# Normalising the first attention's outputs and the next batch's tokens on ScalarE, adding them on GpSimd, with VectorE's statistics in pieces of four tiles

## The chip, the cores and the metric

One Trainium2 chip, eight cores that all run the same program on the same tokens; only the last stages differ, where each core keeps its own tile of queries. The metric is the device time of the slowest core, in microseconds. TensorE multiplies, VectorE, ScalarE and GpSimd work elementwise and reduce, SyncE issues the DMAs. Each engine runs its instructions in order and waits on semaphores.

## What is computed

Four blocks with a residual each, x + norm(block(norm(x))). The first, a causal attention with 16 heads over 4 batches of 1024 tokens of 128 features, takes two thirds of the time, and the change lies in it alone:

```python
x = x + _layernorm(_L0_attn_ref(_layernorm(x, axis=-1), wq, wk, wv, wo), axis=-1)

def _L0_attn_ref(x, wq, wk, wv, wo):          # x (4, 1024, 128), 16 heads of 64
    q, k, v = ...                             # projections, heads split
    q = apply_rotary_emb(q, cos, sin); k = apply_rotary_emb(k, cos, sin)
    scores = jnp.where(causal, q @ k.T * 64 ** -0.5, -inf)
    out = softmax(scores) @ v
    return out.reshape(batch, seq_len, 1024) @ wo.T

def _layernorm(x, axis=-1, eps=1e-05):
    m = jnp.mean(x, axis=axis, keepdims=True)
    v = jnp.var(x, axis=axis, keepdims=True)
    return (x - m) / jnp.sqrt(v + eps)
```

A gated feed-forward block, a second attention and a mixture of experts follow.

## The kernel before

**Tiling.** Tokens lie in 32 tiles of 128 (eight per batch) in `x_all`. Heads are worked on in pairs, so the attention is a loop over 32 pairs, `g` from 0 to 31, eight per batch (`PAIRS`), written out on every engine as `for g in range(ALL)`. The engines run ahead of one another by fixed amounts: while the scores of pair g are weighed, the maxima of pair g + 2 are taken and pair g + 3 is projected.

**A pair.** TensorE (`pair`) computes scores by key tile and query chunk (L537), weighs values with the exponentials (L563), sums keys (L577), projects queries and keys (L473) and computes scores once more for the row maxima, in nine *visits* (L494). ScalarE (`pair`) takes the exponentials (L1020), and between them copies what is named in the code (L961). GpSimd adds the exponentials of the key tiles (`add_keys`, L1233 and L1239, which waits for ScalarE's copy of the sums before), subtracts neighbouring keys (`key_differences`, L1216) and computes the low parts (`key_low_parts`, L1222). VectorE reduces the visits (L1465), turns queries and keys by the rope (`turn`: multiply, shuffle, add; L1361 and L1429), computes the low query parts (`query_low_parts`, L1361 `ops<-area,ops`, once per pair) and scales the outputs (`scale_out`, L1361 `area<-area`).

**The order on VectorE** in a pair is: rope stages of pair g + 2 with visits 5 to 8 of pair g + 1 between them, visit 0 of pair g + 2, the low query parts, visits 1 to 4, `scale_out(g - 1)`, then the first two rope multiplies of pair g + 3. Visits 0, 1 and 3 use a score bank, 2 and 4 the bank pair `ms`, which also holds the projections and visit 5.

**Normalisation in the loop.** Pairs with `half_out` (g = 10, 11, 18, 19, 26, 27) finish a half of the previous batch's attention output: TensorE projects it (`project_out`, L596) at the end of pairs 9, 10, 17, 18, 25 and 26, ScalarE drains it into `y`, and VectorE takes the statistics (L1372, L1376, epsilon in L1378) after the low query parts, and normalises (L1513) and adds (L1361 `x_all<-x_all,y`) after `scale_out`. Pairs with `next_tokens` (g = 4, 12, 20) normalise the next batch's tokens in the same two places (L1386); TensorE transposes them in the pair after (L464). The inverse roots come from GpSimd (L1209), between its key tiles 5 and 6.

Of the kernel before, what the change touches and what calls it, by code (L numbers as in the profile page):

```python
# [22 lines left out]
ACT = mybir.ActivationFunctionType  # L23
# [114 lines left out]
def block_program(nc, x_in, early, masks, late, rope, wl0, wffn, wmoe, out):  # L138
    with ExitStack() as ctx:
# [3 lines left out]
        def sem(name):  # L143
            return ctx.enter_context(nc.semaphore(name))
# [135 lines left out]
        consts_done, ops_prepared = sem("consts_done"), sem("ops_prepared")  # L280

        var_ready, rstd_ready, xn_ready = sem("var_ready"), sem("rstd_ready"), sem("xn_ready")

        full_dve, full_act = sem("full_dve"), sem("full_act")
        bank_free, first_free, max_free = [sem("bank0_free"), sem("bank1_free")], sem("first_free"), sem("max_free")
# [4 lines left out]
        exps, weighed, added = sem("exps"), sem("weighed"), sem("added")  # L290
        av_full, av_free, sums_ready, summed = sem("av_full"), sem("av_free"), sem("sums_ready"), sem("summed")
        inv_ready, scaled, attended = sem("inv_ready"), sem("scaled"), sem("attended")
        out_drained = sem("out_drained")

        ms_dve, ms_act, ms_free, sg_ready = sem("ms_dve"), sem("ms_act"), sem("ms_free"), sem("sg_ready")

# [22 lines left out]
        def batch_of(g):  # L319
            return g // PAIRS  # L320
# [638 lines left out]
        def _(act):  # L959
            def copy(dst, src):  # L960
                return nc.scalar.activation(dst, src, ACT.Copy)  # L961

            full = Tally(full_act)

            def high_part(g, n):

                act.wait_ge(rope_done, CHUNKS * (2 * g + n + 1))
                copy((QH[g % 3], KH[g % 2])[n], (qs, ks)[n]).then_inc(hi_done, 1)
# [28 lines left out]

            def drain_out(b, half):
                act.wait_ge(full_act, full.next())
                if b > 0:  # L1000
                    act.wait_ge(attended, 2 * (b - 1) + half + 1)
                copy(y[:, 4 * half:4 * half + 4, :].rearrange("p n d -> p (n d)"), half1[0]).then_inc(out_drained, 1)

            def drain_av(g, c):
                act.wait_ge(av_full, 2 * g + c + 1)
# [17 lines left out]
            def pair(g):  # L1023
                for kt, c in UNITS:
                    exponentials(g, kt, c)
                    if (kt, c) == (0, 0) and g > 0:
                        drain_av(g - 1, 1)
                    if (kt, c) == (0, 0) and g > PAIRS and g % PAIRS in (2, 3):
                        drain_out(batch_of(g) - 1, g % PAIRS - 2)
                    if (kt, c) == (1, 0) and g > 0:  # L1030
                        drain_sums(g - 1)
                    if (kt, c) == (1, 0) and g + 2 < ALL:
                        high_part(g + 2, 0)
                    if (kt, c) == (3, 0) and g % PAIRS == PAIRS - 3 and batch_of(g) + 1 < B:
                        drain_x(batch_of(g) + 1)
                    if (kt, c) == (3, 0) and g + 2 < ALL:
                        high_part(g + 2, 1)
                    if (kt, c) == (4, 1):
                        drain_av(g, 0)
                    if (kt, c) == (VALUES_AT + 1, 1) and g + 1 < ALL:  # L1040
                        values(g + 1)
                        minus_maxima(g + 1)
                    if (kt, c) == (7, 1) and g + 2 < ALL:
                        high_differences(g + 2)
# [158 lines left out]
        def _(pool):  # L1203
# [3 lines left out]
            def inverse_roots(n=TILES):  # L1207
                pool.wait_ge(var_ready, var_done.next())
                nc.gpsimd.tensor_tensor(rstd[:, 0:n], var[:, 0:n], neghalf[:].broadcast_to([P, n]), ALU.pow).then_inc(rstd_ready, 1)  # L1209

            def key_differences(g):

                pool.wait_ge(qlo_done, g + 1)
                pool.wait_ge(rope_done, 2 * CHUNKS * (g + 1))
                nc.gpsimd.tensor_copy(dk[:, 0:P], ks[:, 0:P])
                nc.gpsimd.tensor_tensor(dk[:, P:T], ks[:, P:T], ks[:, 0:T - P], ALU.subtract).then_inc(dk_done, 1)  # L1216

            def key_low_parts(g):

                pool.wait_ge(dk_done, g + 1)  # L1220
                pool.wait_ge(dhi_done, g + 1)
                nc.gpsimd.tensor_tensor(DL[g % 2], dk, DH[g % 2].bitcast(F32), ALU.subtract).then_inc(klo_done, 1)  # L1222
# [35 lines left out]
            for g in range(2):  # L1258
                key_differences(g)
                key_low_parts(g)  # L1260
            for g in range(ALL):
                for kt in range(1, TILES):
                    if kt == 6 and (g > PAIRS and g % PAIRS in (2, 3) or g % PAIRS == PAIRS - 4 and batch_of(g) + 1 < B):

                        inverse_roots()
                    if kt == 6 and g + 2 < ALL:
                        key_differences(g + 2)
                    for h in range(2):
                        add_keys(g, kt, h)
                if g + 2 < ALL:  # L1270
                    key_low_parts(g + 2)


            for _ in range(5):
# [79 lines left out]
        def _(dve):  # L1354
# [146 lines left out]
                last.then_inc(attended, 1)  # L1501
                dve.wait_ge(attended, 2 * b + half + 1)

            def drained_moments(b, half):

                dve.wait_ge(out_drained, 2 * b + half + 1)
                moments(4, lambda i: y[:, 4 * half + i, :])

            def add_drained(b, half):
                dve.wait_ge(rstd_ready, rstd_done.next())  # L1510
                for i in range(4):
                    tile = y[:, 4 * half + i, :]
                    last = nc.vector.tensor_scalar(tile, tile, mv[:, i, 0:1], rstd[:, i:i + 1], ALU.subtract, ALU.mult)  # L1513
                settle(last)
                first = b * TILES + 4 * half
                x = x_all[:, first:first + 4, :]
                tt(x, x, y[:, 4 * half:4 * half + 4, :], ALU.add).then_inc(attended, 1)
                dve.wait_ge(attended, 2 * b + half + 1)

            def batch_tokens(b, known=False):  # L1520
                normalise(TILES, lambda i: x_all[:, b * TILES + i, :], lambda i: y[:, i, :], normal, known)
# [15 lines left out]
            for g in range(ALL):  # L1537
                half_out = g > PAIRS and g % PAIRS in (2, 3)
                next_tokens = g % PAIRS == PAIRS - 4 and batch_of(g) + 1 < B
                turn(g + 2, (1, 0), (2, 0))  # L1540
                visits(g + 1, 5)
                turn(g + 2, (1, 1), (2, 1), (0, 2), (1, 2))
                visits(g + 1, 6)
                turn(g + 2, (2, 2), (0, 3), (1, 3))
                visits(g + 1, 7)
                turn(g + 2, (2, 3))
                if g > 0:
                    invert_sums(g - 1)
                visits(g + 1, 8)
                visits(g + 2, 0)  # L1550
                if g + 2 < ALL:
                    query_low_parts(g + 2)
                if half_out:
                    drained_moments(batch_of(g) - 1, g % PAIRS - 2)
                if next_tokens:
                    moments(TILES, lambda i: x_all[:, (batch_of(g) + 1) * TILES + i, :])
                visits(g + 2, 1, 2, 3, 4)
                if g > 0:
                    scale_out(g - 1)
                if half_out:  # L1560
                    add_drained(batch_of(g) - 1, g % PAIRS - 2)
                if next_tokens:
                    batch_tokens(batch_of(g) + 1, known=True)
                turn(g + 3, (0, 0), (0, 1))


# [347 lines left out]
```

## Time and profile before

| | |
|---|---|
| time, median of 3 runs | 1582.91 us (1582.47 to 1584.33) |
| time of the profiled execution | 1577.37 us |
| its span (slowest core) | 1575.5 us (cores 1569.4 to 1575.5) |
| TensorE busy, 10568 matmuls | 1361.4 us |
| VectorE busy, 1936 instructions | 1144.2 us |
| ScalarE busy, 924 instructions | 663.1 us |
| GpSimd busy, 717 instructions | 939.8 us |
| mean granted TensorE clock | 0.938 to 0.940 on all cores |

The profile is of one execution, on its slowest core. Times in rows are microseconds from the start of its span. The clock is given as a share of 2.4 GHz, so 0.5 is the lower level, 1.2 GHz. In a row of the timeline the first number is the start and the second the length, the brackets at its end hold the idle time ahead of it and what ended that; several like instructions in a row stand as one, with their count. Duration of a VectorE or GpSimd instruction includes what it waits for once it has been issued.

### The profile page before, as it was taken

The numbers are of one execution on the slowest core, as the hardware profiler recorded it, in microseconds if no ns is written. First come the engines' busy times: TensorE is split into PE (matmuls) and PEld (weight loads), VectorE is DVE, ScalarE is ACT, GpSimd is POOL, SyncE is SP. The second block draws the span as 40 slices with busy tenths as digits, with TensorE's granted clock in tenths as the row PEclk, the third lists the DMA queues.
The fourth block names the chain that finished last, engine by engine and source line by source line (L and its number), as shares of the span: only waits on it lengthen the run. The fifth ranks groups of instructions, "written<-read, shape, count | busy, mean of one in ns | idle before, by whom it ended". The sixth has DMA issues, their size and how long they took to land.

```text
span 1575.5 us, 27832 instructions; the slowest of 8 cores (1569.4 to 1575.5 us)
## 1 busy us (share of the span) xinstructions
PE 1361.4 (86%) x10568; PEld 794.9 (50%) x10568; DVE 1144.2 (73%) x1936; ACT 663.1 (42%) x924; POOL 939.8 (60%) x717
## 2 busy tenths in 40 slices
PE   3699989999988999998899999899677668898296
PEld 2255545556644555664455566455464334555165
DVE  4788897887888888688888878882468777553623
ACT  1145544454434455443454544445211345665032
POOL 2178877887667888677788777788324434330000
PEclk8699999999999999999999999999898889999588
DMA  3001000010000010000011000011040000000000
GB/s 111 4 7 35 24 20 20 24 36 20 20 20 20 20 39 20 20 21 20 20 29 30 20 20 20 24 32 43 15 150 0 1 1 1 1 2 1 0 1 8
DMA packets 19973, 36.38 MB, mean 23 GB/s; under 512 B 3904, under 2 KB 13824, under 8 KB 19456
## 3 DMA queue, kind: packets, MB, share of 16 engines
q1 hardware_dynamic: 19840, 34.59, 8.0%
q8 instruction: 85, 1.39, 0.4%
q14 instruction: 48, 0.39, 0.1%
HBM read 33.50 MB, written 0.52 MB: 22 GB/s over the span
## 4 chain that ended last, share of the span: by engine, by line
PE 68%; DVE 18%; issue 7%; ACT 3%; POOL 3%; DMA 1%; SPq 0%; DVEq 0%; POOLq 0%; ACTq 0%
PE av L563 16%; PE st L537 13%; PE ms L473 6%; PE ms L494 5%; PE ms L481 4%; DVE mxs L1465 3%; PE av L596 3%; DVE extra L1361 3%; DVE area L1386 2%; PE st L494 2%; DVE area L1361 2%; PE ms L577 2%; PE ms L795 2%; PE st L904 2%; PE av L914 2%
## 5 line engine op out<-in xcount | busy, mean ns | idle before, releaser
L1239 POOL TENSOR_TENSOR area<-area 128x640 f32<-128x640 f32 (+5 forms) x256 | 342.6, 1366 | 1.7 <-ACT area L1020 1.7
L537 PE MATMUL st<-ops 64*128 64x512 f32 (+3 forms) x2304 | 276.1, 357 | 10.5 <-ACT area L1020 6.9
L1465 DVE TENSOR_REDUCE mxs<-ms 128x2 f32<-128x1024 f32 (+3 forms) x283 | 236.8, 865 | 65.8 <-PE ms L502 60.3
L1020 ACT ACTIVATE area<-st 128x1024 f32<-128x1024 f32 (+3 forms) x256 | 198.1, 807 | 198.0 <-PE st L537 111.5
L537 PEld LDWEIGHTS st<-ops 64*128 64x128 f32 x2304 | 195.1, 185 | 133.7 <-issue 100.4
L1361 DVE TENSOR_TENSOR extra<-ms,area 128x1024 f32<-128x1024 f32 x128 | 153.7, 1221 | 84.8 <-PE ms L473 84.6
L563 PE MATMUL av<-area 128*64 128x512 f32 (+3 forms) x1024 | 204.0, 513 | 2.2 <-ACT area L1020 2.2
L1209 POOL TENSOR_TENSOR rstd<-var,neghalf 128x8 f32<-128x8 f32 (+3 forms) x34 | 46.9, 1381 | 255.8 <-DVE var L1378 255.4
L1239 POOL TENSOR_TENSOR area<-area,p_more 128x768 f32<-128x768 f32 (+3 forms) x128 | 176.0, 1395 | 0.7 <-ACT p_more L1020 0.7
L961 ACT ACTIVATE ops<-area 128x1024 fp32r<-128x1024 f32 x96 | 101.5, 1057 | 116.5 <-DVE area L1361 76.8
L494 PE MATMUL ms<-ops 64*128 64x512 f32 (+1 forms) x566 | 113.1, 413 | 40.8 <-DVE extra L1361 27.6
L1465 DVE TENSOR_REDUCE mxs<-st 128x2 f32<-128x1024 f32 (+2 forms) x101 | 120.9, 1201 | 34.2 <-PE st L494 18.0
L473 PE MATMUL ms<-xT,w 128*128 128x512 f32 x256 | 140.8, 656 | 3.6 <-ACT xT L961 1.7
L1020 ACT ACTIVATE p_more<-st 128x1024 f32<-128x1024 f32 (+2 forms) x128 | 99.0, 807 | 95.7 <-PE st L537 50.7
L961 ACT ACTIVATE area<-ms 128x512 f32<-128x512 f32 (+1 forms) x100 | 59.4, 595 | 167.1 <-PE ms L577 119.1
L1361 DVE TENSOR_TENSOR area<-extra 128x512 f32<-128x512 f32 x128 | 112.6, 882 | 4.2
L1676 DVE TENSOR_REDUCE mxs<-ms 128x1 f32<-128x512 f32 x128 | 85.2, 688 | 32.7 <-PE ms L795 32.5
L563 PE MATMUL av<-p_more,area 128*64 128x512 f32 (+3 forms) x512 | 103.7, 513 | 0.0
L1232 POOL COPY area<-area 128x128 f32<-128x128 f32 x42 | 12.7, 302 | 150.8 <-ACT area L961 138.7
L1429 DVE STREAM_SHUFFLE extra<-extra 128x512 f32<-128x512 f32 x128 | 93.6, 735 | 0.0
L1313 POOL TENSOR_TENSOR parts<-parts,area 128x512 fp32r<-128x512 f32 x32 | 41.0, 1287 | 83.7 <-ACT area L1098 83.2
L563 PEld LDWEIGHTS av<-area 128*64 128x64 f32 x1024 | 61.7, 138 | 56.5 <-issue 37.7
(185 smaller groups left out, 2414.2 us busy)
## 6 DMA issues: line engine op xcount, KB each, us to landing
area<-inverse SPq DMA_DIRECT2D x64, 256.0 KB, 4.0
area<-wmoe SPq DMA_DIRECT2D x8, 514.0 KB, 13.0
w<-wl SPq DMA_DIRECT2D x32, 128.0 KB, 2.4
w<-wl SPq DMA_DIRECT2D x32, 64.0 KB, 1.9
rows<-area SPq DMA_DIRECT2D x128, 2.0 KB
area<-late SPq DMA_DIRECT2D x1, 1622.5 KB, 9.1
x_all<-x_in SPq DMA_DIRECT2D x1, 1536.0 KB, 14.5
area<-rope SPq DMA_DIRECT2D x1, 1024.0 KB, 11.0
```

The costliest lines, as they stand in the source:

```text
L473: nc.tensor.matmul(take(j % 2), w0[:, kind, :], xT[:, batch_of(g) % 2, c * CH:(c + 1) * CH], start=True, stop=True).then_inc(full_dve, 1)
L481: mm = nc.tensor.matmul(to[:, i * P:(i + 1) * P], xT[:, batch_of(g) % 2, (4 * k + i) * P:(4 * k + i + 1) * P], w0[:, 2, :], start=True, st ...
L494: last[h] = nc.tensor.matmul(to[:, h, off:off + width], QH[u][r, i * P:(i + 1) * P], KH[g % 2][r, c * CH:c * CH + width], start=True, stop ...
L537: last[h] = nc.tensor.matmul(st_pair[c][:, h, a - c * CH:CH], k[r], q[r, a:z], start=(kt == 0 and n == 0), stop=(n == len(products) - 1), ...
L563: mm = nc.tensor.matmul(av[h * C0:(h + 1) * C0, a:z], v0[:, g % 2, kt, h * C0:(h + 1) * C0], p0[(TILES * g + kt) % SPARE][:, h, a:z], star ...
L961: return nc.scalar.activation(dst, src, ACT.Copy)
L1020: nc.scalar.activation(p0[(TILES * g + kt) % SPARE][:, :, a:z], st_pair[c][:, :, a - c * CH:CH], ACT.Exp, scale=SCALE0).then_inc(exps, 1)
L1239: done = nc.gpsimd.tensor_tensor(total[:, cols], total[:, cols], this[:, cols], ALU.add)
L1361: return nc.vector.tensor_tensor(dst, a, b, op)
L1429: nc.vector.stream_shuffle(turned[:, j % 2, 1], turned[:, j % 2, 1], SWAP).then_inc(dve_own, own.up())
L1465: last = nc.vector.tensor_reduce(columns[:, c if i >= 4 else 2, :, i], source[:, :, off:off + width], AX.X, ALU.max)
L1676: nc.vector.tensor_reduce(mx[:, c, column:column + 1], source, AX.X, ALU.max).then_inc(m_free, 1)
```

## The change

VectorE no longer normalises or adds in these nine pairs. It keeps the statistics: `bn_stats` in pieces of four tiles, then, in a second part between visits 2 and 3, the aggregates, the epsilon and a negation of the means. GpSimd computes the inverse roots and their product with the negated mean (`roots_and_shifts`) at the end of the pair, after the low key parts. ScalarE normalises with the root as scale and the product as bias, in the next pair after its second key tile (`normalise_out`, `normalise_tokens`); for the outputs GpSimd adds the result to `x_all` at the start of the pair after that (`add_out`). `drain_out` no longer waits for `attended`.

```diff
             def drain_out(b, half):
                 act.wait_ge(full_act, full.next())
-                if b > 0:
-                    act.wait_ge(attended, 2 * (b - 1) + half + 1)
...
+            def normalised(n, source, dst, signal):
+
+                act.wait_ge(shift_ready, shifts.next())
+                for i in range(n):
+                    last = nc.scalar.activation(dst(i), source(i), ACT.Identity, scale=rstd[:, i:i + 1], bias=var[:, i:i + 1])
+                last.then_inc(signal, 1)
+
+            def normalise_out(b, half):
+                tile = lambda i: y[:, 4 * half + i, :]
+                normalised(4, tile, tile, normed)
+
+            def normalise_tokens(b):
+                if b > 1:
+                    act.wait_ge(attended, 2 * (b - 1))
+                normalised(TILES, lambda i: x_all[:, b * TILES + i, :], lambda i: y[:, i, :], xn_ready)
...
                     if (kt, c) == (1, 0) and g + 2 < ALL:
                         high_part(g + 2, 0)
+                    if (kt, c) == (1, 0) and g > PAIRS and g % PAIRS in (3, 4):
+                        normalise_out(batch_of(g) - 1, g % PAIRS - 3)
+                    if (kt, c) == (1, 0) and g % PAIRS == PAIRS - 3 and batch_of(g) + 1 < B:
+                        normalise_tokens(batch_of(g) + 1)
...
+            def roots_and_shifts(n):
+                inverse_roots(n)
+                pool.wait_ge(rstd_ready, var_done.seen())
+                nc.gpsimd.tensor_tensor(var[:, 0:n], mv[:, 0:n, 0], rstd[:, 0:n], ALU.mult).then_inc(shift_ready, 1)
+
+            def add_out(b, half):
+                pool.wait_ge(normed, 2 * b + half + 1)
+                x = x_all[:, b * TILES + 4 * half:b * TILES + 4 * half + 4, :]
+                nc.gpsimd.tensor_tensor(x, x, y[:, 4 * half:4 * half + 4, :], ALU.add).then_inc(attended, 1)
...
             for g in range(ALL):
+                if g > PAIRS and g % PAIRS in (4, 5):
+                    add_out(batch_of(g) - 1, g % PAIRS - 4)
                 for kt in range(1, TILES):
-                    if kt == 6 and (g > PAIRS and g % PAIRS in (2, 3) or g % PAIRS == PAIRS - 4 and batch_of(g) + 1 < B):
-
-                        inverse_roots()
...
                 if g + 2 < ALL:
                     key_low_parts(g + 2)
+                if g > PAIRS and g % PAIRS in (2, 3):
+                    roots_and_shifts(4)
+                if g % PAIRS == PAIRS - 4 and batch_of(g) + 1 < B:
+                    roots_and_shifts(TILES)
...
+            def statistics(source, *tiles):
+                for i in tiles:
+                    last = nc.vector.bn_stats(stats[:, i, :], source(i))
+                last.then_inc(dve_own, own.up())
+
+            def negated_moments(n):
+
+                dve.wait_ge(dve_own, own.seen())
+                apart(dve)
+                for i in range(n):
+                    last = nc.vector.bn_aggr(mv[:, i, :], stats[:, i, :])
                 settle(last)
-                first = b * TILES + 4 * half
-                x = x_all[:, first:first + 4, :]
-                tt(x, x, y[:, 4 * half:4 * half + 4, :], ALU.add).then_inc(attended, 1)
-                dve.wait_ge(attended, 2 * b + half + 1)
+                nc.vector.tensor_scalar(var[:, 0:n], mv[:, 0:n, 1], EPS, None, ALU.add).then_inc(dve_own, own.up())
+                nc.vector.tensor_scalar(mv[:, 0:n, 0], mv[:, 0:n, 0], -1.0, None, ALU.mult).then_inc(var_ready, var_done.up())
+                rstd_done.up()
...
-                turn(g + 2, (1, 1), (2, 1), (0, 2), (1, 2))
+                turn(g + 2, (1, 1), (2, 1))
+                if next_tokens:
+                    statistics(token, 0, 1, 2, 3)
+                turn(g + 2, (0, 2), (1, 2))
...
                 if half_out:
-                    drained_moments(batch_of(g) - 1, g % PAIRS - 2)
+                    half = g % PAIRS - 2
+                    dve.wait_ge(out_drained, 2 * (batch_of(g) - 1) + half + 1)
+                    statistics(lambda i: y[:, 4 * half + i, :], 0, 1, 2, 3)
                 if next_tokens:
-                    moments(TILES, lambda i: x_all[:, (batch_of(g) + 1) * TILES + i, :])
-                visits(g + 2, 1, 2, 3, 4)
+                    statistics(token, 4, 5, 6, 7)
+                visits(g + 2, 1, 2)
+                if half_out:
+                    if half > 0:
+                        dve.wait_ge(normed, 2 * (batch_of(g) - 1) + 1)
+                    elif batch_of(g) > 1:
+                        dve.wait_ge(xn_ready, batch_of(g))
+                    negated_moments(4)
+                if next_tokens:
+                    if batch_of(g) > 0:
+                        dve.wait_ge(normed, 2 * batch_of(g))
+                    negated_moments(TILES)
+                visits(g + 2, 3, 4)
                 if g > 0:
                     scale_out(g - 1)
-                if half_out:
-                    add_drained(batch_of(g) - 1, g % PAIRS - 2)
-                if next_tokens:
-                    batch_tokens(batch_of(g) + 1, known=True)
                 turn(g + 3, (0, 0), (0, 1))
```

## Rows read from the trace of the kernel before

**Rows 1.** The page, busy time of each engine, share of the span, instructions.

```profile
PE 1361.4 (86%) x10568; PEld 794.9 (50%) x10568; DVE 1144.2 (73%) x1936; ACT 663.1 (42%) x924; POOL 939.8 (60%) x717
```

**Rows 2.** Stretches: start:end length, busy time (count) per engine, clock, DMA share, GB/s.

```profile
375.62:412.37 36.75, 36.26 (x311) 23.48 (x310) 25.36 (x34) 15.65 (x23) 25.43 (x20) 1.00 0.07 20
412.37:449.35 36.98, 36.33 (x311) 23.58 (x310) 32.31 (x47) 15.64 (x23) 26.98 (x21) 1.00 0.09 23
449.35:486.17 36.82, 32.09 (x247) 16.97 (x246) 32.24 (x47) 15.05 (x22) 27.00 (x21) 0.91 0.08 22
486.17:524.88 38.71, 33.09 (x255) 17.89 (x254) 32.90 (x58) 16.02 (x24) 27.97 (x22) 0.91 0.10 26
585.18:615.33 30.15, 29.38 (x247) 16.31 (x246) 25.29 (x33) 15.05 (x22) 25.47 (x20) 1.00 0.10 26
```

**Rows 3.** Timeline of VectorE at the end of pair 11.

```profile
458.61 2.26 DVE L1513 TENSOR_SCALAR y<-y,mv,rstd 128x128 f32<-128x128 f32 x4
...
463.71 2.35 DVE L1361 TENSOR_TENSOR extra<-ms,area 128x1024 f32<-128x1024 f32 x2
```

**Rows 4.** Timeline of VectorE at the end of pair 12.

```profile
501.13 2.34 DVE L1361 TENSOR_TENSOR extra<-ms,area 128x1024 f32<-128x1024 f32 x2
```

**Rows 5.** Timeline of TensorE, visit 5 behind pair 11.

```profile
466.20 0.79 PE L494 MATMUL ms<-ops 64*128 64x512 f32 x2 [3.98 <-DVE extra L1361]
```

**Rows 6.** Timeline of VectorE in plain pair 15: visits 1 to 3, scaling, multiply.

```profile
587.26 1.23 DVE L1465 TENSOR_REDUCE mxs<-st 128x2 f32<-128x1024 f32 x1 [0.79 <-PE st L502]
588.40 1.22 DVE L1465 TENSOR_REDUCE mxs<-ms 128x2 f32<-128x1024 f32 x1
590.16 1.23 DVE L1465 TENSOR_REDUCE mxs<-st 128x2 f32<-128x1024 f32 x1 [0.54 <-PE st L494]
...
592.43 1.22 DVE L1361 TENSOR_TENSOR area<-area 128x1024 f32<-128x1024 f32 x1
595.15 2.35 DVE L1361 TENSOR_TENSOR extra<-ms,area 128x1024 f32<-128x1024 f32 x2 [1.51 <-PE ms L473]
```

**Rows 7.** Timeline of GpSimd at the end of plain pair 15.

```profile
589.73 2.09 POOL L1216 TENSOR_TENSOR area<-area 128x896 f32<-128x896 f32 x1
...
592.49 2.57 POOL L1239 TENSOR_TENSOR area<-area 128x256 f32<-128x256 f32 x3
595.01 2.39 POOL L1222 TENSOR_TENSOR ops<-area,ops 128x1024 fp32r<-128x1024 f32 x1
602.09 0.29 POOL L1232 COPY area<-p_more 128x128 f32<-128x128 f32 x1 [4.68 <-ACT area L961]
```

**Rows 8.** Epsilons by line, 200 to 1000 us; timeline of both engines near 498.

```profile
L1378 DVE TENSOR_SCALAR var<-mv 128x4 f32<-128x4 f32 (+1 forms) x9 | 6.9, 762 | 0.3
...
497.77 2.41 DVE L1386 TENSOR_SCALAR y<-x_all,mv,rstd 128x128 f32<-128x128 f32 x1
497.73 2.37 POOL L1222 TENSOR_TENSOR ops<-area,ops 128x1024 fp32r<-128x1024 f32 x1
```

**Rows 9.** Timeline of TensorE, scores in and behind plain pair 15.

```profile
576.95 1.25 PE L537 MATMUL st<-ops 64*128 64x512 f32 x12
...
592.06 0.86 PE L537 MATMUL st<-ops 64*128 64x512 f32 x6
```

**Rows 10.** Timeline of ScalarE in pair 15, exponentials behind the copies.

```profile
573.23 1.51 ACT L1020 ACTIVATE p_more<-st 128x1024 f32<-128x1024 f32 x2 [0.48 <-PE st L537]
```

**Rows 11.** By line and shape, whole span: busy us, mean ns, idle before.

```profile
L1112 ACT ACTIVATE extra<-st,bias_high,area 128x256 fp32r<-128x256 f32 x8 | 4.6, 576 | 0.0
L1096 ACT ACTIVATE parts<-ms,bias_high,area 128x512 fp32r<-128x512 f32 x16 | 12.8, 797 | 2.1 <-PE ms L767 2.1
L1209 POOL TENSOR_TENSOR rstd<-var,neghalf 128x8 f32<-128x8 f32 x24 | 39.3, 1637 | 94.1 <-DVE var L1378 93.7
L1289 POOL TENSOR_TENSOR area<-area 128x512 f32<-128x512 f32 x4 | 5.1, 1267 | 0.3
L1372 DVE BATCH_NORM_STATS2 stats<-y 128x6 f32<-128x128 f32 x36 | 8.1, 277 | 0.2
```

More of the change, by code:

```diff
@@ L282, in block_program @@
         var_ready, rstd_ready, xn_ready = sem("var_ready"), sem("rstd_ready"), sem("xn_ready")
+        shift_ready = sem("shift_ready")
         full_dve, full_act = sem("full_dve"), sem("full_act")
@@ L292, in block_program @@
         inv_ready, scaled, attended = sem("inv_ready"), sem("scaled"), sem("attended")
-        out_drained = sem("out_drained")
+        out_drained, normed = sem("out_drained"), sem("normed")
         ms_dve, ms_act, ms_free, sg_ready = sem("ms_dve"), sem("ms_act"), sem("ms_free"), sem("sg_ready")
@@ L961, in copy @@
                 return nc.scalar.activation(dst, src, ACT.Copy)
-            full = Tally(full_act)
+            full, shifts = Tally(full_act), Tally(shift_ready)
             def high_part(g, n):
@@ L1502, in add_attention @@
                 dve.wait_ge(attended, 2 * b + half + 1)
[L1504 to L1513, printed above, removed]
+            def statistics(source, *tiles):
[7 more added lines that the diff above has]
+                    last = nc.vector.bn_aggr(mv[:, i, :], stats[:, i, :])
                 settle(last)
-                first = b * TILES + 4 * half
-                x = x_all[:, first:first + 4, :]
-                tt(x, x, y[:, 4 * half:4 * half + 4, :], ALU.add).then_inc(attended, 1)
-                dve.wait_ge(attended, 2 * b + half + 1)
+                nc.vector.tensor_scalar(var[:, 0:n], mv[:, 0:n, 1], EPS, None, ALU.add).then_inc(dve_own, own.up())
+                nc.vector.tensor_scalar(mv[:, 0:n, 0], mv[:, 0:n, 0], -1.0, None, ALU.mult).then_inc(var_ready, var_done.up())
+                rstd_done.up()
             def batch_tokens(b, known=False):
@@ L1539, in _ @@
                 next_tokens = g % PAIRS == PAIRS - 4 and batch_of(g) + 1 < B
+                token = lambda i: x_all[:, (batch_of(g) + 1) * TILES + i, :]
                 turn(g + 2, (1, 0), (2, 0))
                 visits(g + 1, 5)
-                turn(g + 2, (1, 1), (2, 1), (0, 2), (1, 2))
+                turn(g + 2, (1, 1), (2, 1))
+                if next_tokens:
+                    statistics(token, 0, 1, 2, 3)
+                turn(g + 2, (0, 2), (1, 2))
                 visits(g + 1, 6)
```

## The prediction

> **What bounds the kernel now.** I read the spans of the cores first (all within 6 us of each other, so one core speaks for all), then the engines' busy time: TensorE is at 86% of the span, VectorE at 73%, GpSimd at 60%, ScalarE at 42% [rows 1]. A share over the span says little here, so I cut the first attention into cycles, each from one pair's query subtraction on VectorE to the next one's, and read each as one stretch [rows 2]. A plain cycle lasts 30.15 us, of which TensorE is busy 29.38 at clock 1.00: TensorE is the bound of a plain cycle. A cycle with one half of an output projection in it (9 to 10) lasts 36.75, and the one with the other half (10 to 11) 36.98, TensorE busy 36.3 in both: also TensorE's. Two kinds of cycle are different. From pair 11 to 12, behind the second half's residual add, the cycle lasts 36.82 with TensorE busy only 32.09 and the clock at 0.91. From pair 12 to 13, behind the next batch's tokens, it lasts 38.71. Each kind occurs three times (11, 19, 27 and 4, 12, 20). So 36.82 - 30.15 = 6.67 us and 38.71 - 30.15 = 8.56 us are lost or spent there, three times each.
>
> Where they go is seen on VectorE. In pair 11 the four scale-and-subtract instructions start at 458.61 and the next pair's rope multiply comes only at 463.71 [rows 3], 14.36 us behind that cycle's beginning at 449.35; in a plain cycle it comes at 595.15 [rows 6], 9.97 behind 585.18. VectorE is 4.39 us late, and TensorE, whose visit 5 needs the banks that the multiply frees, stands still for 3.98 us [rows 5]. Of the 6.67 us the remaining 2.28 follow with the lower clock: a mean of 0.91 over 36.8 us is some 7 us at the lower of the two levels (1.2 instead of 2.4 GHz), entered after TensorE had stood still. In pair 12 the eight token instructions put the multiply at 501.13, 14.96 behind the cycle's beginning [rows 4], 4.99 late; with the same 2.28 that leaves 8.56 - 4.99 - 2.28 = 1.29 us for the eight transposes of the tokens, which are real work and stay. After pairs 10, 18 and 26 VectorE is as late, but TensorE runs the other half of the projection meanwhile; those cycles pay 36.98 - 36.75 = 0.23 us.
>
> All that can be won is thus 3 x 6.67 + 3 x (8.56 - 1.29) + 3 x 0.23 = 42.5 us.
>
> **The change, part by part.**
>
> 1. Removed from VectorE, behind `scale_out`: in six pairs 463.71 - 458.61 = 5.1 us [rows 3], in three the eight token instructions, which put the multiply 4.99 late [rows 4]. All of it stood on the path to the rope multiply (six times ahead of an idle TensorE), so if nothing came in its place, VectorE would reach the multiply in time and the 42.5 us would be gained. The clock's share goes with the stall.
>
> 2. Statistics in pieces. Four `bn_stats` stand before visit 1, where VectorE is idle for 0.79 us in a plain pair [rows 6], and the tokens' other four stand in an idle piece between two rope stages; at 0.277 us each [rows 11] four take at most 1.1 us, less where they overlap: I take 0.9. I count them at nothing; without that cover they would cost 0.9.
>
> 3. The second part of the statistics, between visits 2 and 3, is where I expect most of the gain to be given back. On the clock of the plain pair [rows 6, 7]: visit 2 ends at 589.6, the aggregates take about 0.4 (four) to 0.65 (eight), so the addition of epsilon is issued at 590.0 to 590.2. GpSimd runs its key subtraction from 589.73 to 591.82 then. What such an instruction does beside GpSimd is seen in the trace: the nine epsilon instructions of the attention took 0.76 us in the mean, and a token instruction issued at 497.77 during a GpSimd subtraction (497.73 to 500.10) took 2.41 and ended with it, at 500.18 [rows 8]. In the old place the epsilon met short additions; in the new one it meets a long subtraction, so it ends near 591.85. The negation behind it is new. No row has its form (in place, every second element); the nearest is the epsilon row, which was held up. GpSimd's next addition fills the 0.7 us up to 592.49 now [rows 7]; if it goes first, the negation ends at about 592.65, and if the negation isn't held up, at 592.0. I take the first. Visit 3 then starts at 592.55 instead of 590.16, 2.4 us late, and ends at 593.8. TensorE's scores of the next pair for the first 512 queries, which need that bank, start at 592.06 now [rows 9], so they move by 1.7 us (1.1 if the negation is free).
>
> By the Trainium skill ("VectorE: DVE Perf Modes", What auto-detection actually checks) a one-source instruction with source and destination in SBUF and even outer sizes uses both read ports, so it would place the negation among those that GpSimd holds up; by it the sum is the one with 1.7, and without it the one with 1.1.
>
> 4. `scale_out` follows. Visits 3 and 4 end so that it is issued at about 594.8 (it was 592.43). GpSimd has by then finished its key additions (that one and the negation to 592.65, then the three that take 2.57 us now with the 1.2 of `scale_out` among them, so 1.4 alone: 594.1) and is in the low key parts, 2.39 us long [rows 7]. `scale_out` reads two SBUF tensors, as the residual add does, so I let it wait to 596.5 and end at 597.5; the multiply starts at 597.4 instead of 595.15, 2.3 us late. TensorE's wait of item 3 lies within these 2.3. Six sites have nothing on TensorE to hide this (4, 11, 12, 19, 20, 27): 6 x 2.3 = 13.8. The three with a projection behind them (10, 18, 26) pay only item 3: 3 x 1.7 = 5.1. Together 18.9 us given back (bounds: 0 if nothing blocks, some 27 if each site loses 3).
>
> 5. ScalarE gains four instructions of 128x128 with scale and bias in six pairs, eight in three. 128x256 of that form took 0.576 and 128x512 0.797 [rows 11], so 128x128 is about 0.47, less an overlap of some 0.1 between neighbours: 1.5 to 1.9 us for four, 2.9 to 3.7 for eight. They come behind the copy that ends at 572.75 (573.23 less 0.48 of idle [rows 10]); the next exponential takes about 1, and the scores that need it start at 576.95 [rows 9]: a cover of 3.2 us. Four cost nothing; eight cost 0 to 0.5, and I take 0. GpSimd's additions for those keys come up to 1 us later and have its idle 4.68 us behind them [rows 7].
>
> 6. GpSimd does the powers at the pair's end instead of at the sixth key tile, where they stood ahead of the key subtraction; that takes 1.64 us from in front of the subtraction, and I count no gain for it, since cycle 10 to 11 shows the lateness of that place costing at most 0.23. At the new place it runs powers (1.64), a small product (not above the 0.5 of small instructions; I take 0.3) and in six pairs an addition of 128x512 (1.27) [rows 11], 3.2 us, from 597.5 to 600.7; its next key sum waits until 602.09 plus the 2.3. Hidden by the idle 4.68 us [rows 7]; uncovered, 3.2 us per site. The tokens' normalised form is ready at about 576, and the transposes stand behind the scores that start at 576.95 [rows 9].
>
> The Trainium skill ("GPSIMD Engine Reference", Engine selection) says that elementwise addition belongs on VectorE, GpSimd being about twice as slow. By that rule the moved addition would be a loss wherever GpSimd's time counts; the trace shows that GpSimd is idle at this place, so by the trace its length enters the sum as nothing.
>
> **Sum.** 42.5 - 18.9 = 23.6 us. The profiled execution took 1577.37 us (its span is 1575.5); it becomes 1553.8. The median of the runs, 1582.91, is 5.5 above the profiled one; with the same gain it is **1559.3 us**, -1.5%.
>
> **The rivals.**
>
> A. Nothing blocks at the new place (epsilon and negation slip between GpSimd's instructions, or VectorE's lateness is absorbed before visit 5). For it: the four `bn_stats` fit the idle time, and in pair 10 the whole of the old statistics cost only 0.23 us. Against: the epsilon's mean of 0.76 us over nine [rows 8] leaves none of them free. Gain 41, 1542 us. Chance 0.16.
>
> B. `scale_out` isn't held up, only epsilon and negation: it is issued 0.3 to 0.7 us after the low key parts start, and a little shift turns the order. Nine sites at 1.1 to 1.7: 42.5 - 12.6 = 30, 1553 us. Chance 0.21.
>
> C. The clock still falls. TensorE waits 1.7 us and then 0.6 at the six uncovered sites; the falls seen came after some 4 us of standstill. If it falls at all six, 6 x 2.28 = 13.7 more: gain 10, 1573 us. Chance 0.12.
>
> D. Slower: ScalarE's queue becomes the bound. Its normalising waits for GpSimd's product (and the tokens' for the addition), and all exponentials stand behind it. It decides where GpSimd comes more than 8 us later than item 6 has it: 4 us of margin before ScalarE asks, about 1.5 of cover behind it, and 23.6 / 9 = 2.6 per site. At 10 us late it loses (10 - 5.5) x 9 = 40, 17 more than the gain: 1600 us. Against it: GpSimd's 4.68 us idle in every pair. Chance 0.07.
>
> **How the numbers follow.** The forecast has 0.44. The range leaves out D and takes in A and C: 1541 to 1574. A measurement of this kernel can tell about 0.2%, 3.2 us, from no change. Forecast, A, B and most of C are faster: 0.87. Same gets 0.05 (part of C, with ScalarE's 0.5 us per batch on top), slower 0.08.
>
> **What would show it.** The cycles 11 to 12 and 12 to 13 should last about 32.5 and 33.7 at clock 1.00, 10 to 11 about 38.5, 5 to 6 still 30.15. The epsilon should last over 1.5 us and the negation near 0.7, `scale_out` over 2, and TensorE should idle about 1.7 us before the next pair's second group of scores. ScalarE should show no wait above 1 us for GpSimd's product. Cycles of 30.2 and 31.5 speak for A; a clock below 0.95 in them for C; waits of the exponentials behind the normalising for D.

## The result and the profile after

The changed kernel takes 1564.69 us (median; 1561.49 to 1565.63) where the kernel before took 1582.69 in the same session: a ratio of 0.9886 [0.9871, 0.9901], 18.0 us faster where 23.6 were forecast. Measured again in another session it took 1559.84 (1558.36 to 1561.94), ratio 0.9838 [0.9785, 0.9890]. In some executions the cores of one die ran at a lower granted clock and some per cent longer; times given here leave these out (one of two in E3, three of five when E2 was measured again). The profiled execution took 1561.49 us, its span is 1559.7 on core 2, and the cores lie between 1548.1 and 1559.7, wider apart than before.

The page of after, busy times (before: [rows 1]):

```profile
PE 1359.3 (87%) x10568; PEld 795.3 (51%) x10568; DVE 1129.0 (72%) x1891; ACT 681.6 (44%) x972; POOL 943.6 (61%) x732
```

VectorE lost 45 instructions and only 15 us, ScalarE gained 48 instructions and 18.5 us. These sums do not tell what the change is worth; the lengths of the cycles do. Stretches of core 2 cut as in [rows 2], cycles 10 to 11, 11 to 12, 12 to 13 and the plain 15 to 16:

```profile
407.48:446.07 38.59, 36.52 (x311) 23.42 (x310) 30.34 (x44) 17.16 (x27) 26.56 (x22) 1.00 0.07 20
446.07:478.39 32.32, 29.64 (x247) 16.28 (x246) 31.06 (x47) 16.56 (x26) 27.79 (x23) 1.00 0.09 26
478.39:514.34 35.95, 33.64 (x255) 18.57 (x254) 30.67 (x47) 19.18 (x32) 28.84 (x24) 0.91 0.09 25
574.66:604.82 30.16, 29.39 (x247) 16.30 (x246) 25.31 (x34) 15.04 (x22) 25.47 (x20) 1.00 0.10 26
```

and cycle 12 to 13 on core 7, 11 to 12 on core 5:

```profile
478.23:511.82 33.59, 30.78 (x255) 17.24 (x254) 30.53 (x47) 19.12 (x32) 28.88 (x24) 1.00 0.09 27
```

```profile
445.50:479.06 33.56, 31.23 (x247) 17.22 (x246) 31.12 (x47) 16.68 (x26) 27.78 (x23) 0.95 0.09 26
```

Where the clock stayed at 1.00 the cycles last 32.3 and 33.6 us, against 32.5 and 33.7 forecast, and 10 to 11 lasts 38.59 against 38.5; the plain cycle is unchanged. But the same cycle is longer on other cores, with a mean clock of 0.95 or 0.91.

VectorE and GpSimd in pair 11, core 2 (timelines; the place of [rows 6, 7]):

```profile
450.42 0.37 DVE L1546 BATCH_NORM_AGGREGATE mv<-stats 128x2 f32<-128x6 f32 x4
450.82 1.91 DVE L1548 TENSOR_SCALAR var<-mv 128x4 f32<-128x4 f32 x1
452.65 0.78 DVE L1549 TENSOR_SCALAR mv<-mv 128x4 f32<-128x4 f32 x1
453.34 1.21 DVE L1497 TENSOR_REDUCE mxs<-st 128x2 f32<-128x1024 f32 x1
...
455.60 2.70 DVE L1393 TENSOR_TENSOR area<-area 128x1024 f32<-128x1024 f32 x1
458.23 2.34 DVE L1393 TENSOR_TENSOR extra<-ms,area 128x1024 f32<-128x1024 f32 x2
```

```profile
450.61 2.10 POOL L1245 TENSOR_TENSOR area<-area 128x896 f32<-128x896 f32 x1
452.67 1.40 POOL L1268 TENSOR_TENSOR area<-area 128x256 f32<-128x256 f32 x2
...
454.86 2.36 POOL L1251 TENSOR_TENSOR ops<-area,ops 128x1024 fp32r<-128x1024 f32 x1
457.19 1.99 POOL L1228 TENSOR_TENSOR rstd<-var,neghalf 128x4 f32<-128x4 f32 x1
459.25 0.20 POOL L1233 TENSOR_TENSOR var<-mv,rstd 128x4 f32<-128x4 f32 x1
459.41 1.29 POOL L1238 TENSOR_TENSOR x_all<-x_all,y 128x512 f32<-128x512 f32 x1
465.15 0.29 POOL L1261 COPY area<-area 128x128 f32<-128x128 f32 x1 [4.46 <-ACT area L962]
```

Read across: the epsilon, four elements wide, is issued at 450.82 inside GpSimd's key subtraction (450.61 to 452.71) and ends with it; the negation meets the next addition; visit 3 starts at 453.34; `scale_out`, 2.70 long, meets the low key parts and ends 1.08 us behind them; the multiply starts at 458.23, 12.16 behind the cycle's beginning, against 9.97 in a plain pair [rows 6]. TensorE waits twice for this (timeline, core 2):

```profile
454.70 0.96 PE L538 MATMUL st<-ops 64*128 64x512 f32 x6 [1.58 <-ACT area L1035]
...
460.72 0.49 PE L495 MATMUL ms<-ops 64*128 64x512 f32 x2 [0.49 <-DVE extra L1393]
```

The first wait is put down to ScalarE's exponential, but what ends just ahead of it is visit 3 (453.34 + 1.21), which frees the bank; E2 below confirms it. ScalarE and its new instructions, in the pairs behind 11 and 12:

```profile
465.86 1.64 ACT L1007 ACTIVATE y<-y,var,rstd 128x128 f32<-128x128 f32 x4
...
500.58 3.18 ACT L1007 ACTIVATE y<-x_all,var,rstd 128x128 f32<-128x128 f32 x8
503.66 1.48 ACT L1035 ACTIVATE area<-st 128x1024 f32<-128x1024 f32 x2
```

No wait for GpSimd's product stands ahead of either, and GpSimd is still idle for 4.46 us.

### The profile page after: what moved, and what is told of

It reads as the page before. It is cut to its first block and busy times, and to the rows that moved or that the text cites. A ratio compares the mean times of both kernels' runs of the same rounds, so it can differ in the third digit from the quotient of the medians.

```text
span 1559.7 us, 27848 instructions; the slowest of 8 cores (1548.1 to 1559.7 us)
## 1 busy us (share of the span) xinstructions
PE 1359.3 (87%) x10568; PEld 795.3 (51%) x10568; DVE 1129.0 (72%) x1891; ACT 681.6 (44%) x972; POOL 943.6 (61%) x732
## 5 line engine op out<-in xcount | busy, mean ns | idle before, releaser
L1268 POOL TENSOR_TENSOR area<-area 128x640 f32<-128x640 f32 (+5 forms) x256 | 335.6, 1337 | 2.7 <-ACT area L1035 2.5
L1228 POOL TENSOR_TENSOR rstd<-var,neghalf 128x8 f32<-128x8 f32 (+3 forms) x34 | 52.1, 1531 | 255.9 <-DVE var L1410 255.8
L564 PE MATMUL av<-area 128*64 128x512 f32 (+3 forms) x1024 | 198.4, 502 | 2.2 <-ACT area L1035 2.2
L1268 POOL TENSOR_TENSOR area<-area,p_more 128x768 f32<-128x768 f32 (+3 forms) x128 | 172.5, 1368 | 1.1 <-ACT p_more L1035 1.1
```

The lines of the kernel that those rows point to most:

```text
L564: mm = nc.tensor.matmul(av[h * C0:(h + 1) * C0, a:z], v0[:, g % 2, kt, h * C0:(h + 1) * C0], p0[(TILES * g + kt) % SPARE][:, h, a:z], star ...
L1268: done = nc.gpsimd.tensor_tensor(total[:, cols], total[:, cols], this[:, cols], ALU.add)
```

## The experiments

Theory L, the forecast's: what is given back comes from the places at which the epsilon, the negation and `scale_out` meet long GpSimd instructions. Against it stand that ScalarE's added instructions or GpSimd's work at the pair's start cost the time, and that the clock does.

**E1. Epsilon and negation on GpSimd, ahead of the powers.**

```diff
-                settle(last)
-                nc.vector.tensor_scalar(var[:, 0:n], mv[:, 0:n, 1], EPS, None, ALU.add).then_inc(dve_own, own.up())
-                nc.vector.tensor_scalar(mv[:, 0:n, 0], mv[:, 0:n, 0], -1.0, None, ALU.mult).then_inc(var_ready, var_done.up())
+                last.then_inc(var_ready, var_done.up())
...
             def roots_and_shifts(n):
-                inverse_roots(n)
+                pool.wait_ge(var_ready, var_done.next())
+                nc.gpsimd.tensor_scalar(mv[:, 0:n, 0], mv[:, 0:n, 0], -1.0, None, ALU.mult)
+                nc.gpsimd.tensor_scalar(var[:, 0:n], mv[:, 0:n, 1], EPS, None, ALU.add).then_inc(pool_own, own.up())
+                pool.wait_ge(pool_own, own.seen())
+                nc.gpsimd.tensor_tensor(rstd[:, 0:n], var[:, 0:n], neghalf[:].broadcast_to([P, n]), ALU.pow).then_inc(rstd_ready, 1)
```

> The changed kernel with epsilon and negation taken off VectorE: GpSimd does both (two instructions of 128x4 or 128x8 ahead of its powers); VectorE keeps only bn_stats and bn_aggr between the visits. Theory L (VectorE loses 2.4 us at visit 3 and 2.3 at the rope multiply because two of its instructions, and then scale_out, are held up by GpSimd): visit 3 comes within 0.4 us of the plain pair's place, scale_out about 1.2 us long again; cycles 10 to 11: 36.7 to 37.0 us (38.59 now), 11 to 12: 30.2 to 30.5 (32.35), 12 to 13: 31.4 to 32.3 (33.58 and more), clock 1.00 in all of them; the kernel some 16 to 20 us faster than the changed one, near 0.977 of the kernel before. Rival S (the statistics themselves, or ScalarE's longer queue, cost those 2 us): the cycles stay at 38.6, 32.3 and 33.6 and the time with them.

Measured: 1541.27 us (1537.04 to 1545.12), ratio 0.9697 [0.9635, 0.9759]. Cycle 11 to 12 on core 0, and VectorE and GpSimd in it:

```profile
440.15:470.31 30.16, 29.39 (x247) 16.50 (x246) 27.13 (x45) 16.45 (x26) 28.38 (x25) 1.00 0.10 27
```

```profile
445.12 1.23 DVE L1501 TENSOR_REDUCE mxs<-st 128x2 f32<-128x1024 f32 x1 [0.26 <-PE st L495]
...
447.39 1.22 DVE L1397 TENSOR_TENSOR area<-area 128x1024 f32<-128x1024 f32 x1
450.13 2.35 DVE L1397 TENSOR_TENSOR extra<-ms,area 128x1024 f32<-128x1024 f32 x2 [1.52 <-PE ms L474]
```

```profile
452.45 0.23 POOL L1232 TENSOR_SCALAR mv<-mv 128x4 f32<-128x4 f32 x1
452.75 0.23 POOL L1233 TENSOR_SCALAR var<-mv 128x4 f32<-128x4 f32 x1
```

The cycle is a plain one again: visit 3 waits for TensorE, `scale_out` takes 1.22, and the multiply waits 1.52 for TensorE, as in [rows 6]. On all eight cores the cycles are 30.2, 31.4 and 36.75 us at clock 1.00. The 31.4 leaves 1.24 for the transposes, against the 1.29 worked out. Two instructions of 0.2 us cost GpSimd nothing that shows. All that the change has else, ScalarE's instructions among it, is free in these cycles. From the start to the last query subtraction the eight cores take 1012.0 us in the mean, 21.6 and 19.5 less than in the two traces of the change (1033.6 and 1031.5), where 16 to 20 were expected.

**E6. The same two instructions stay on VectorE, behind the two rope multiplies.**

```diff
-                settle(last)
+                last.then_inc(dve_own, own.up())
+
+            def epsilon_and_negation(n):
+                dve.wait_ge(dve_own, own.seen())
                 nc.vector.tensor_scalar(var[:, 0:n], mv[:, 0:n, 1], EPS, None, ALU.add).then_inc(dve_own, own.up())
...
                 turn(g + 3, (0, 0), (0, 1))
+                if half_out:
+                    epsilon_and_negation(4)
+                if next_tokens:
+                    epsilon_and_negation(TILES)
```

> The changed kernel with epsilon and negation still on VectorE, but behind the two rope multiplies at the pair's end; the aggregates stay between visits 2 and 3. Theory L says the place counts, not the instructions: there GpSimd has finished its low key parts and waits. Cycles 10 to 11: 36.75 (38.59 in the changed kernel); 11 to 12: 30.4 to 31.2, as shuffle and rope add come 0.3 us later and the add may meet GpSimd's product and addition; 12 to 13: 31.7 to 32.4; no falls of the clock; the time within 8 us of the kernel with both on GpSimd. Rival I (the two instructions cost their time wherever they stand): 38 and 32, as in the changed kernel.

Measured: 1542.62 us (1541.83 to 1542.95), ratio 0.9728 [0.9685, 0.9770]. VectorE, core 2, pair 11:

```profile
446.46 1.22 DVE L1393 TENSOR_TENSOR area<-area 128x1024 f32<-128x1024 f32 x1
449.18 2.35 DVE L1393 TENSOR_TENSOR extra<-ms,area 128x1024 f32<-128x1024 f32 x2 [1.50 <-PE ms L474]
451.46 0.16 DVE L1551 TENSOR_SCALAR var<-mv 128x4 f32<-128x4 f32 x1
451.52 0.16 DVE L1552 TENSOR_SCALAR mv<-mv 128x4 f32<-128x4 f32 x1
```

The same two instructions take 0.16 each instead of 1.91 and 0.78: it is the place that costs, not their number or their engine. The cycles are 30.30, 31.53 and 36.75, again at clock 1.00 throughout; the first two are 0.13 longer than in E1.

**E2. Only the negation moves to GpSimd** (behind its wait, ahead of the powers; the epsilon stays).

```diff
-                nc.vector.tensor_scalar(mv[:, 0:n, 0], mv[:, 0:n, 0], -1.0, None, ALU.mult).then_inc(var_ready, var_done.up())
...
+                nc.gpsimd.tensor_scalar(mv[:, 0:n, 0], mv[:, 0:n, 0], -1.0, None, ALU.mult).then_inc(pool_own, own.up())
```

> Only the negation moves to GpSimd, the epsilon stays on VectorE. Theory L: visit 3 comes 0.6 us sooner, so the cycles that a projection covers (10 to 11, 18 to 19, 26 to 27) go from 38.59 to about 37.95 on every core; the uncovered ones stay at 32.35 and 33.58, since scale_out still meets GpSimd's low key parts and waits for their end. Rival N (each held-up instruction adds its own time everywhere): 11 to 12 falls by 0.6 too, to 31.7.

Measured: 1559.97 us (one execution); cycle 10 to 11 is 37.90 on all cores, but 11 to 12 stays at 32.34, and 12 to 13 is 33.72, 0.14 longer than in the change. VectorE and TensorE, core 5, pair 11:

```profile
446.57 1.91 DVE L1551 TENSOR_SCALAR var<-mv 128x4 f32<-128x4 f32 x1
448.40 1.21 DVE L1500 TENSOR_REDUCE mxs<-st 128x2 f32<-128x1024 f32 x1
...
450.66 3.40 DVE L1396 TENSOR_TENSOR area<-area 128x1024 f32<-128x1024 f32 x1
453.99 2.34 DVE L1396 TENSOR_TENSOR extra<-ms,area 128x1024 f32<-128x1024 f32 x2
```

```profile
449.76 0.97 PE L538 MATMUL st<-ops 64*128 64x512 f32 x6 [0.88 <-DVE mxs L1500]
...
456.48 0.50 PE L495 MATMUL ms<-ops 64*128 64x512 f32 x2 [1.18 <-DVE extra L1396]
```

Visit 3 is 0.7 earlier, and `scale_out` is issued that much earlier and takes that much longer (3.40 for 2.70), as it still waits for the low key parts: the multiply is 12.17 behind the cycle's beginning, as in the change. TensorE's first wait is 0.70 shorter than the change's 1.58, as visit 3 is earlier, and its second 0.69 longer than 0.49. So at the uncovered sites `scale_out` sets the length, at the covered ones the wait for visit 3. The clock fell in none of these cycles. The kernel was measured again:

> The negation on GpSimd once more: its first trace showed the uncovered cycles as long as in the changed kernel (32.34, 33.7) and not one fall of the clock in 72 cycles. Theory: TensorE's standstill of these cycles is split into two shorter waits, of 1.1 and some 1.2 us, and the clock stays; again no falls, and 4 to 6 us less than the changed kernel, 2 of them from the three covered cycles. Rival: the falls come and go by themselves; then falls here too, and only 2 us less.

The three cycles are again 37.90, 32.34 and 33.72, and no clock fell. The 4 to 6 us less than in the change do not show in the times: 1559.07 us in the profiled execution and 1570.26 in another, against 1559.84. Up to the last query subtraction the eight cores take 1029.2 us in the mean (1028.9 in E2's first trace), 2.3 to 4.7 less than in the change; what follows lasts up to 530 us on single cores here.

**E3. GpSimd begins the low key parts only when `scale_out` is done**, in the nine pairs.

```diff
+                if g > PAIRS and g % PAIRS in (2, 3) or g % PAIRS == PAIRS - 4 and batch_of(g) + 1 < B:
+                    pool.wait_ge(scaled, g)
                 if g + 2 < ALL:
                     key_low_parts(g + 2)
```

> In the nine pairs GpSimd waits for scale_out before its low key parts; everything else as in the changed kernel. Theory L: scale_out is 1.2 to 1.5 us instead of 2.7, the multiply starts about 1.4 us sooner, so 11 to 12 falls from 32.35 to what TensorE's wait for visit 3 leaves, 31.8 to 32.0, and 12 to 13 from 33.58 to 33.0 to 33.2; 10 to 11 stays at 38.59. Rival N (scale_out's length is hidden, visit 3 alone counts): 32.35 and 33.58 stay.

Measured: 1558.76 us (one execution). GpSimd and VectorE, core 2, pair 11:

```profile
457.14 2.36 POOL L1251 TENSOR_TENSOR ops<-area,ops 128x1024 fp32r<-128x1024 f32 x1 [1.99 <-DVE area L1395]
...
460.71 1.28 POOL L1238 TENSOR_TENSOR x_all<-x_all,y 128x512 f32<-128x512 f32 x1
```

```profile
455.86 1.21 DVE L1395 TENSOR_TENSOR area<-area 128x1024 f32<-128x1024 f32 x1
458.14 2.35 DVE L1395 TENSOR_TENSOR extra<-ms,area 128x1024 f32<-128x1024 f32 x2 [1.07 <-PE ms L474]
...
461.26 1.28 DVE L1395 TENSOR_TENSOR area<-extra 128x512 f32<-128x512 f32 x1
```

`scale_out` is back at 1.21, yet the cycle lasts 32.59, not the 31.8 to 32.0 expected (31.96 only where the negation was free). Two things are next in line. The multiply could start at 457.07 and waits 1.07 for TensorE's projection, which the late visit 3 has moved: at 458.14 - 446.32 = 11.82 it is only 0.34 earlier than in the change. And the rope addition, 0.69 in the change and in E1, takes 1.28 (0.59 more): the added wait has moved `add_out` into its way. 0.59 - 0.34 = 0.25 is what the cycle is longer than the change's 32.34. Cycle 12 to 13 bears this out: there the powers are of eight and longer, the rope addition goes ahead of `add_out` and keeps its 0.69 (core 0: 0.69 beside 1.72 for `add_out`), and the cycle is 33.24, shorter by the whole 0.34 than the change's 33.58.

**E4. ScalarE normalises the tokens twice** (the first result is overwritten later), which doubles item 5's cost.

```diff
-                normalised(TILES, lambda i: x_all[:, b * TILES + i, :], lambda i: y[:, i, :], xn_ready)
+                normalised(2 * TILES, lambda i: x_all[:, b * TILES + i % TILES, :], lambda i: (xT[:, b % 2].rearrange('p (n d) -> p n d', d=D), y)[i // TILES][:, i % TILES, :], xn_ready)
```

> ScalarE normalises the tokens twice, the first eight into a place that is overwritten later: 16 instructions instead of 8, 3.2 us more on ScalarE in pairs 5, 13 and 21, nothing else changed. If the cover is what the prediction counted (3.2 us, all but about 0.2 used up by the eight), the cycles 4 to 5, 12 to 13 and 20 to 21 grow by about 3 us each, from 33.58 to 36.5, by TensorE waiting for exponentials. If ScalarE's queue has more room than that (rival), they grow by less than 1 us. The other cycles stay.

Measured: 1572.53 us (one execution). ScalarE in pair 5, core 4, what TensorE waits for behind it, and the cycle 4 to 5:

```profile
233.95 3.18 ACT L1007 ACTIVATE xT<-x_all,var,rstd 128x128 f32<-128x128 f32 x8
237.03 3.17 ACT L1007 ACTIVATE y<-x_all,var,rstd 128x128 f32<-128x128 f32 x8
```

```profile
241.16 1.25 PE L538 MATMUL st<-ops 64*128 64x512 f32 x12 [2.85 <-ACT area L1035]
```

```profile
214.15:250.30 36.15, 30.64 (x255) 17.08 (x254) 30.93 (x47) 22.15 (x40) 27.24 (x23) 1.00 0.10 26
```

The second eight add 237.03 - 233.95 = 3.08 us to ScalarE and 36.15 - 33.57 = 2.58 to the cycle: the first eight had left 0.5 of cover. This is the one of the 24 such cycles (three on each of eight cores) in which the clock stayed at 1.00; with TensorE waiting 2.85 us at a stretch, it fell in the other 23.

**The change again**, for the falls of the clock.

> The changed kernel once more, for a second look at the clock: in its first trace 18 of the 48 uncovered cycles on eight cores had a mean clock of 0.95 or 0.91 and were 1.1 to 2.4 us longer. If falls are a matter of the waits in these cycles, about as many again, and 1.0 us or so per fall.

Measured: 1559.84 us, as above. The trace has 13 falls in the 48 uncovered cycles (six on each of eight cores) and 2 in the 24 covered ones; the first trace had 20 (the expectation speaks of 18, a miscount) and 2. One such fall, TensorE on core 5, pair 11: its resumption, and the stretches before, in and behind the fall:

```profile
454.13 1.62 PE L538 MATMUL st<-ops 64*128 64x512 f32 x6 [1.55 <-DVE mxs L1497]
```

```profile
450.78:454.19 3.41, 1.49 (x12) 0.88 (x10) 3.41 (x4) 2.35 (x3) 3.41 (x5) 1.00 0.01 2
454.19:457.61 3.42, 3.42 (x20) 2.20 (x20) 3.42 (x2) 1.02 (x1) 3.42 (x3) 0.50 0.02 5
457.61:461.02 3.41, 3.41 (x24) 1.78 (x20) 2.26 (x3) 0.91 (x2) 2.43 (x3) 1.00 0.00 0
```

The clock falls to the lower level as TensorE resumes after 1.55 us, and is full again 3.42 us later. The same six scores take 1.62 instead of core 2's 0.96. Part of this is regained, since TensorE, late, waits 0.16 instead of 0.49 for the multiply; 1.1 to 1.2 us per fall remain (33.56 against 32.34).

Whether it can fall goes with the negation. VectorE's negation is either held up (0.78, to the end of GpSimd's next addition) or free (0.16), as here (VectorE, core 6, pair 10):

```profile
408.67 1.91 DVE L1548 TENSOR_SCALAR var<-mv 128x4 f32<-128x4 f32 x1
410.50 0.16 DVE L1549 TENSOR_SCALAR mv<-mv 128x4 f32<-128x4 f32 x1
...
412.83 3.33 DVE L1393 TENSOR_TENSOR area<-area 128x1024 f32<-128x1024 f32 x1
```

The starts do not tell which it will be: here it is issued at 410.50 and GpSimd's addition at 410.52, in the held-up case of core 2 at 452.65 and 452.67. What decides stays open. Cycles of the nine pairs on eight cores, two traces of the change and of E2, one of E3:

| | TensorE's longest wait | cycles | falls |
|---|---|---|---|
| the change, negation held up | 1.54 to 1.58 us | 88 | 37 |
| the change, negation free | up to 1.12 us | 56 | 0 |
| E2, no negation on VectorE | up to 1.19 us | 144 | 0 |
| E3, negation held up | 1.54 to 1.58 us | 56 | 19 |
| E3, negation free | up to 0.96 us | 16 | 0 |

In the uncovered cycles of the change and of E2 the sum of the three waits of TensorE around this place (the first of them 0.36) is the same 2.4 us with a held and a free negation, where the clock stayed at 1.00. What differs is how the rest is divided: about 1.6 and 0.5, or 0.9 and 1.1 to 1.2. Falls go with the longest wait, not with the sum: in the covered cycles with the negation held up the sum is only 1.9, and the clock fell in 4 of 27; in the uncovered ones it fell in 33 of 61 with the negation held up and in none of 35 with it free. Why it falls in one cycle and not in the next with the same waits is not shown.

## Why the prediction was right, and where it was not

The time came out 5.4 us above the forecast's 1559.3 in the first session and 0.5 above it in the second, within the range. The cycles give the account without the rest of the kernel. From the start to the last query subtraction (span less what follows it), the mean of the eight cores went from 1053.7 to 1033.6 us (1031.5 in the second trace): 20.1 and 22.2 gained, where 23.6 were forecast. That the second session's time comes within 0.5 is in part luck, as the terms below show.

- **What can be won** (42.5): E1 gains 1053.7 - 1012.0 = 41.7, E6 41.0. Right to 0.8, the clock's 2.28 per site among it.
- **Items 1 and 2**: right. The pieces of `bn_stats` are hidden; E1 and E6 keep them and have plain cycles.
- **Item 3**: right in mechanism and size. The epsilon takes 1.91, and 1.65 behind eight aggregates, where it is issued 0.27 later and ends at the same place (over 1.5 forecast); the negation takes 0.78 (0.7), the wait before the second scores is 1.58 (1.7). That the negation could go either way was named with both ends; it does both, in 88 and 56 cycles. Item 3 drew on the Trainium skill ("VectorE: DVE Perf Modes", What auto-detection actually checks), by which the negation uses both read ports and so is among the instructions that GpSimd can hold up; the trace agrees in the 88 cycles where it took 0.78 beside GpSimd's next addition (as at 452.65), while in 56 it took 0.16 at the same place.
- **Item 4**: right. `scale_out` takes 2.70 (over 2) and the multiply is 12.16 - 9.97 = 2.2 us late (2.3). With the clock at 1.00 an uncovered site costs 2.18 (32.34 - 30.16), a covered one 1.84 (38.59 - 36.75) where 1.7 was forecast, or 1.22 with a free negation. E2 shows that this, not item 3, sets the six uncovered sites, and E3 that it can't be taken away alone: TensorE's wait of item 3 is next. Rival B, without this hold, was not seen on any core.
- **Item 5**: right. Four take 1.64 (1.5 to 1.9), eight 3.18 (2.9 to 3.7). The cover was counted at 3.2; by E4 it is some 3.6, as 2 x 3.08 us of ScalarE's time lengthened the cycle by 2.58.
- **Item 6**: right for this kernel only. Powers, product and addition are hidden as forecast. They take 3.5 us (457.19 to 460.70), not 3.2: the powers take 1.99 for four and 2.62 for eight while `scale_out` still runs, against 1.04 and 1.67 in E1. But the 4.68 us of idle were not the only condition: moved 1.3 us later, as in E3, the addition costs 0.6 beside the rope at the sites 11, 19 and 27.
- **The step that failed: the clock.** The prediction had it at 1.00 in all these cycles, with rival C, a fall at all six sites at 2.28 each, as the only other case, since the falls seen before had come after some 4 us of standstill. The runs show falls after 1.54 to 1.58 us, and neither case came about: the clock fell at 20 and at 13 of 48 uncovered sites in the two traces, at 1.1 to 1.2 us each (once in each trace 2.4; in the first that is core 2's 35.95 at clock 0.91). Over eight cores the first trace has 20 x 1.15 + 1.2 + 2 x 1.5 = 27 us of it (the last term its two covered falls), 3.4 per core, nearly the 23.6 - 20.1 = 3.5 that is missing (two smaller terms about cancel: the free negations at 8 covered sites gave back 0.6 per core, and the two small losses below took 0.5). In the second trace the falls took 2.4 per core, and free negations at 13 of the 24 covered sites gave back 1.0. Core 2, the slowest, has falls in four cycles. Rival C's place and cause (a standstill of TensorE) were right, its all-or-nothing was not: one instruction, held up by 0.6 us or not, decides whether it can happen.
- **Not foreseen**: the slowest core. What follows the last query subtraction lasts 516.2 to 523.0 us on the cores before and 516.2 to 522.2 after (to 531.0 in E1). With falls at changing sites as well, the slowest core is one with much of both, and the median moves by some us between sessions while the undisturbed cycles do not. Left open are two small losses that all cores show in the changed kernel, 0.27 in cycle 25 to 26 (gone in E1, kept in E6) and 0.23 in 28 to 29 (kept in both), and 0.35 in E2's cycle 27 to 28 (32.69); nothing was tried on them.
- **Rivals A and D**: not seen in the change. A's cycles (30.2 and 31.5) are those that E1 and E6 reach.

E1 is the version that beats both kernels: its ratio to the kernel before is 0.9697, the change's 0.9886 and 0.9838, each measured in a session of its own. E6 and the change were measured in one session: 1542.62 against 1559.84 us.

## What to carry to other kernels

Before moving small VectorE instructions, put GpSimd's timeline beside VectorE's and ask of each place what GpSimd is doing then: here two instructions of four or eight elements cost 17 us of 1560 in one place (the change against E6), and next to nothing a few instructions later. A term that stands on one held-up instruction should carry both ends into the rivals of every later step, the clock's too. And of two waits on one path, taking away the second brings only what the first lets through (0.34 of 1.5 us in E3), and delaying one engine to clear another's way can put its next instruction into the way of the one after.

## What the runs showed of the hardware that was not expected

- An instruction of 128x4 that takes 0.16 us takes 1.91 when it is issued 0.2 us after the start of a 2.1 us GpSimd subtraction. The Trainium skill ("SBUF — State Buffer", Who interferes with whom) calls the pair of ports that VectorE and GpSimd share an exclusive lock; the rows of the change agree, down to the end that the two instructions share (452.7).
- GpSimd's powers did not hold up the rope addition, which reads two SBUF tensors. GpSimd and VectorE of E1, core 0, pair 12:

```profile
483.26 1.67 POOL L1235 TENSOR_TENSOR rstd<-var,neghalf 128x8 f32<-128x8 f32 x1
```

```profile
483.42 0.69 DVE L1397 TENSOR_TENSOR area<-extra 128x512 f32<-128x512 f32 x1
```

  The addition took 0.69 within the 1.67 us of the powers, but 1.28 beside `add_out` in E3. By that section of the Trainium skill the addition should have waited for the powers to end; the measurement decides.
- VectorE holds up GpSimd as well: the powers of 128x4 took 1.99 us where `scale_out` was still running at their start (457.19; `scale_out` until 458.30) and 1.04 in E1, and `add_out` took 1.72 instead of 1.28 beside the rope addition in E3's cycle 12 to 13.
- TensorE's clock can fall after a wait of under 1.6 us: it did in 37 of 88 cycles of the change and 19 of 56 of E3; where no wait was over 1.2 us, it fell in none of 216.
